# A two-group attention kernel: the end of the first attention reordered, and the group norm and first layer norm of its two groups spread over GpSimd and ScalarE

### Which function is being tuned?

```python
# stage 1: attention over the 256 positions of an image
attn = softmax(q @ k.T / sqrt(32))
out = gamma * (attn @ v) + x
x = group_norm(out, groups=8) * gn_w + gn_b       # 4 channels x 256 positions
# stage 2: tokens, windowed attention
t = x.reshape(B, C, 256).transpose(0, 2, 1)
def _ln_t(v): return (v - mean(v)) / sqrt(var(v) + 1e-5)   # over 32 channels
t = t + window_attention(_ln_t(t))                # windows of 16 tokens, 4 heads
# stage 3: tokens through the top 2 of 8 experts
t = t + experts(_ln_t(t))
```

### What does the change do?

On TensorE, average0 is called for one half of the positions at a time: the first half of group zero goes ahead of turn0(1, 3), the second behind it. norm_gather(0) now stands ahead of prepare_center, the second fill has 4 matmuls and not 8, and ln_var0(0) stands ahead of ln_center0(1). The scaling of scale0[0] moves from ScalarE to VectorE. The three small terms of the group norm of group zero move from VectorE to GpSimd, and its tokens from VectorE to ScalarE. On VectorE norm_aggregate(0) stands ahead of mix_add(1). On ScalarE ln_rsqrt0 is split into its logarithm and its exponential, and the order is square(0), log(0), square(1), exp(0), log(1), exp(1). Declarations of semaphores are left out below.

```diff
@@ -280,8 +281,20 @@
                                    copied[g][:, 3, :].unsqueeze(1).broadcast_to([P, CHUNKS, T]), ALU.mult)\
                     .then_inc(gated3_ready, 1)
 
+            def norm_apply_terms():
+
+                pool.wait_ge(norm_mv_ready, 1)
+                pool.tensor_scalar(norm_mean_w[0][:], norm_mv[0][:, 0:1], gn_w, -1.0, ALU.mult, ALU.mult)\
+                    .then_inc(norm_terms, 1)
+                pool.wait_ge(norm_rstd_ready, 1)
+                pool.tensor_tensor(norm_scale[0][:], norm_rstd[0][:], gn_w, ALU.mult).then_inc(norm_terms, 1)
+                pool.wait_ge(norm_terms, 2)
+                pool.tensor_scalar(norm_neg_shift[0][:], norm_mean_w[0][:], norm_rstd[0][:], gn_b, ALU.mult, ALU.add)\
+                    .then_inc(norm_bias_ready, 1)
+
             widen0(0)
             widen0(1)
+            norm_apply_terms()
             apply_gate3(0)
             apply_gate3(1)
 
@@ -350,16 +363,16 @@
                                                    prob0[g][:, half, b, to * P:(to + 1) * P], ident)
                 last.then_inc(turn0_done[g], 1)
 
-            def average0(g):
+            def average0(g, to):
 
                 pe.wait_ge(turned0_dve[g], TURNED0_ON_DVE[g])
                 if TURNED0_ON_DVE[g] < GB:
                     pe.wait_ge(turned0_act[g], GB - TURNED0_ON_DVE[g])
-                for to in range(HALVES):
-                    for b in range(GB):
-                        last = mm(bank[g][b * C:(b + 1) * C, PV0_BANK, 0:T], v0[g][:, to, b * C:(b + 1) * C],
-                                  prob0_t[g][:, b, to, :], start=(to == 0), stop=(to == HALVES - 1))
-                last.then_inc(pv0_done, 1)
+                for b in range(GB):
+                    last = mm(bank[g][b * C:(b + 1) * C, PV0_BANK, 0:T], v0[g][:, to, b * C:(b + 1) * C],
+                              prob0_t[g][:, b, to, :], start=(to == 0), stop=(to == HALVES - 1))
+                if to == HALVES - 1:
+                    last.then_inc(pv0_done, 1)
 
             def spread0(g):
 
@@ -379,7 +392,7 @@
                     .then_inc(norm_gather_done, 1)
 
             def ln_center0(g):
-                pe.wait_ge(tok_ready, g + 1)
+                pe.wait_ge((tok0_ready, tok_ready)[g], 1)
                 mm(bank[g][:, CENTER_BANK[0], 0:T], center, tok[g][:], start=True, stop=True)\
                     .then_inc(centered_done[0], 1)
 
@@ -552,18 +565,20 @@
             turn0(1, 1)
             spread0(0)
             turn0(1, 2)
-            average0(0)
+            average0(0, 0)
             turn0(1, 3)
+            average0(0, 1)
             spread0(1)
-            average0(1)
+            average0(1, 0)
+            average0(1, 1)
+            norm_gather(0)
             prepare_center()
-            norm_gather(0)
             fill(1, 6)
             norm_gather(1)
-            fill(1, 8)
+            fill(1, 4)
             ln_center0(0)
+            ln_var0(0)
             ln_center0(1)
-            ln_var0(0)
             ln_var0(1)
             project1(0)
             project1(1)
@@ -630,9 +645,9 @@
                 act.wait_ge(turn0_done[g], b + 1)
                 act.activation(prob0_t[g][:, b, :, :], bank[g][:, b, :], ACT.Copy).then_inc(turned0_act[g], 1)
 
-            def scale(g):
-                act.wait_ge(spread0_done, g + 1)
-                act.activation(scale0[g][:], bank[0][:, SPREAD0_BANK[g], 0:T], ACT.Copy, scale=gamma)\
+            def scale1():
+                act.wait_ge(spread0_done, 2)
+                act.activation(scale0[1][:], bank[0][:, SPREAD0_BANK[1], 0:T], ACT.Copy, scale=gamma)\
                     .then_inc(scale0_ready, 1)
 
             def norm_rsqrt(g):
@@ -653,12 +668,17 @@
                                             bias=center_proj[:, P:P + 1])
                 square.then_inc(sq_ready[n], 1)
 
-            def ln_rsqrt0(g):
-                nonlocal steps
+            def norm_apply0():
+                act.wait_ge(norm_bias_ready, 1)
+                act.activation(tok[0][:], mixed[0][:], ACT.Identity, bias=norm_neg_shift[0][:],
+                               scale=norm_scale[0][:]).then_inc(tok0_ready, 1)
+
+            def ln_log0(g):
                 act.wait_ge(var_done[0], g + 1)
-                act.activation(ln_log[g][:], bank[g][:, LN_VAR_BANK, 0:T], ACT.Ln, bias=eps).then_inc(act_step, 1)
-                steps += 1
-                act.wait_ge(act_step, steps)
+                act.activation(ln_log[g][:], bank[g][:, LN_VAR_BANK, 0:T], ACT.Ln, bias=eps).then_inc(log_ready, 1)
+
+            def ln_exp0(g):
+                act.wait_ge(log_ready, g + 1)
                 act.activation(ln_rstd[g][:], ln_log[g][:], ACT.Exp, scale=-0.5).then_inc(rstd_ready, 1)
 
             def token_rsqrt1(g):
@@ -729,17 +749,19 @@
                 softmax0(0, b)
             for b in range(GB):
                 softmax0(1, b)
-            scale(0)
             turned0(1, 2)
             turned0(1, 3)
-            scale(1)
+            scale1()
             norm_rsqrt(0)
             prepared_center()
+            norm_apply0()
             norm_rsqrt(1)
             ln_square(0, 0)
+            ln_log0(0)
             ln_square(1, 0)
-            ln_rsqrt0(0)
-            ln_rsqrt0(1)
+            ln_exp0(0)
+            ln_log0(1)
+            ln_exp0(1)
             queries1(0)
             queries1(1)
             values1(0, 0)
@@ -810,8 +832,13 @@
                 v.reciprocal(inv0[g][:], sum0[g][:]).then_inc(inv0_ready, 1)
 
 
+            def scale_first():
+                dve.wait_ge(spread0_done, 1)
+                v.tensor_scalar(scale0[0][:], bank[0][:, SPREAD0_BANK[0], 0:T], gamma, None, ALU.mult)\
+                    .then_inc(scale0_dve, 1)
+
             def mix_scale(g):
-                dve.wait_ge(scale0_ready, g + 1)
+                dve.wait_ge((scale0_dve, scale0_ready)[g], 1)
                 dve.wait_ge(pv0_done, g + 1)
                 link(g, v.tensor_tensor(attn0[g][:], bank[g][:, PV0_BANK, 0:T], scale0[g][:], ALU.mult))
 
@@ -1055,21 +1082,18 @@
             turned0(1, 0)
             inverse0(1)
             turned0(1, 1)
+            scale_first()
             mix_scale(0)
             mix_add(0)
             norm_stat(0)
             norm_widen(0)
             mix_scale(1)
+            norm_aggregate(0)
             mix_add(1)
             norm_stat(1)
-            norm_aggregate(0)
             norm_widen(1)
-            norm_mean_weight(0)
             norm_aggregate(1)
-            norm_factor(0)
-            norm_shift(0)
             norm_mean_weight(1)
-            norm_apply(0)
             norm_factor(1)
             norm_shift(1)
             norm_apply(1)
```

More of the change, by code:

```diff
@@ L191, in build @@
             sem(n) for n in ("q0_done", "k0_done", "v0_done", "q0_ready", "v0_ready", "pv0_done"))
-        inv0_ready, inv0_wide_ready, spread0_done, scale0_ready = (
-            sem(n) for n in ("inv0_ready", "inv0_wide_ready", "spread0_done", "scale0_ready"))
+        inv0_ready, inv0_wide_ready, spread0_done, scale0_ready, scale0_dve = (
+            sem(n) for n in ("inv0_ready", "inv0_wide_ready", "spread0_done", "scale0_ready", "scale0_dve"))
         norm_wide_ready, norm_gather_done, norm_mv_ready, norm_rstd_ready = (
@@ L197, in build @@
             sem(n) for n in ("tok_ready", "ln_ready", "centered_ready", "token_rstd_ready"))
-        rstd_ready = sem("rstd_ready")
+        rstd_ready, log_ready, norm_terms, norm_bias_ready, tok0_ready = (
+            sem(n) for n in ("rstd_ready", "log_ready", "norm_terms", "norm_bias_ready", "tok0_ready"))
         centered_done, sq_ready, var_done = (
```

### Where does the old version spend its time?

The page is one execution under the profiler, slowest core; times in us unless marked ns, Lnnn a source line. Parts: engine busy times, 40 slices in busy tenths (PEclk is TensorE's granted clock), DMA queues, the critical chain, the costliest instruction groups (busy, mean ns, idle before and its releaser), DMA issues.

```text
span 57.8 us, 1530 instructions
## 1 busy us (share of the span) xinstructions
PE 47.1 (81%) x613; PEld 34.3 (59%) x613; DVE 38.4 (66%) x108; ACT 30.1 (52%) x86; POOL 9.1 (16%) x18
## 2 busy tenths in 40 slices
PE   2989993897898988985766999879999986989610
PEld 1647862694656566525465998558898844463300
DVE  0000649999999497406957999993368997489530
ACT  0803028999796208285794099286751856513000
POOL 3029993002001000000000000000000000086200
PEclk9999999999999999999999999999999999999998
DMA  0653993000000000000000000000000000000022
GB/s 0 153 168 58 378 388 152 0 0 0 0 11 0 0 0 0 0 0 0 0 6 0 17 0 11 0 0 11 0 0 0 0 0 0 0 0 0 0 91 91
DMA packets 1446, 2.22 MB, mean 38 GB/s; under 512 B 160, under 2 KB 1056, under 8 KB 1440
## 3 DMA queue, kind: packets, MB, share of 16 engines
q1 hardware_dynamic: 1152, 1.93, 9.8%
q10 hardware_dynamic: 288, 0.20, 1.1%
HBM read 1.87 MB, written 0.26 MB: 37 GB/s over the span
## 4 chain that ended last, share of the span: by engine, by line
PE 38%; DVE 28%; ACT 18%; DMA 5%; issue 5%; DVEq 0%; ACTq 0%
ACT prob L625 8%; DMA pack_first<-in_pack_first 5%; ACT q L684 5%; PE bank L503 4%; PE bank L360 4%; PE bank L315 3%; PE bank L349 3%; PE bank L465 3%; DVE gated L1027 2%; PE bank L316 2%; DVE prob L911 2%; DVE shifted L898 2%; PE bank L448 2%; PE bank L404 2%; DVE sum L903 2%
## 5 line engine op out<-in xcount | busy, mean ns | idle before, releaser
L279 POOL TENSOR_TENSOR gated<-spread,copied 128x512 f32<-128x512 f32 x2 | 2.6, 1278 | 33.7 <-ACT spread L718 33.7
L625 ACT ACTIVATE prob<-bank,neg_max 128x256 f32<-128x256 f32 x16 | 7.4, 476 | 0.5 <-DVE neg_max L801 0.3
L801 DVE TENSOR_REDUCE neg_max<-bank 128x2 f32<-128x512 f32 x8 | 5.4, 683 | 0.8 <-PE bank L336 0.7
L792 DVE TENSOR_SCALAR q<-bank,pack_first 128x256 f32<-128x256 f32 x2 | 1.0, 484 | 6.4 <-PE bank L316 6.4
L349 PE MATMUL bank<-pack_second,prob 128*128 128x128 f32 x32 | 4.6, 281 | 0.5 <-ACT prob L625 0.5
L1027 DVE TENSOR_TENSOR gated<-bank,copied 128x512 f32<-128x512 f32 x6 | 3.8, 684 | 1.3 <-PE bank L503 1.3
L349 PEld LDWEIGHTS bank<-pack_second,prob 128*128 128x128 f32 x32 | 3.4, 140 | 1.8 <-ACT prob L625 1.0
L806 DVE COPY prob_t<-bank 128x512 f32<-128x512 f32 x6 | 3.9, 667 | 0.0
L434 PE MATMUL bank<-pack_third,ln_out 128*32 128x128 f32 x128 | 3.7, 273 | 0.0
L496 PE MATMUL bank<-centered,pack_fourth 128*128 128x256 f32 x16 | 3.6, 379 | 0.0
L684 ACT ACTIVATE q<-bank 32x256 f32<-32x256 f32 x8 | 3.0, 374 | 1.2 <-PE bank L426 1.0
(11 more groups left out here) (120 smaller groups left out, 104.9 us busy)
## 6 DMA issues: line engine op xcount, KB each, us to landing
pack_third<-in_pack_third SPq DMA_DIRECT2D x1, 624.0 KB, 4.0
pack_second<-in_pack_second SPq DMA_DIRECT2D x1, 337.0 KB, 2.8
pack_fourth<-in_pack_fourth SPq DMA_DIRECT2D x1, 288.0 KB, 4.2
x_in<-in_x SPq DMA_DIRECT2D x2, 128.0 KB, 2.9
out_tokens<-result SPq DMA_DIRECT2D x2, 128.0 KB, 1.7
pack_first<-in_pack_first ACTq DMA_DIRECT2D x1, 132.0 KB, 3.0
pack_fifth<-in_pack_fifth SPq DMA_DIRECT2D x1, 128.0 KB, 3.9
pack_values<-in_pack_values ACTq DMA_DIRECT2D x1, 64.0 KB, 3.1
```

The lines of the kernel that those rows point to most:

```text
L279: pool.tensor_tensor(gated[g][:, 3 * CHUNKS:, :], spread3[g][:], copied[g][:, 3, :].unsqueeze(1).broadcast_to([P, CHUNKS, T]), ALU.mult)\
L625: act.activation(prob0[g][:, half, b, :], bank[g][:, b, half * T:(half + 1) * T], ACT.Exp, bias=neg_max0[g][:, half, b:b + 1], accum_out=s ...
L801: v.tensor_reduce(neg_max0[g][:, :, b], bank[g][:, b, :].rearrange("p (h t) -> p h t", h=HALVES), AX, ALU.max, negate=True).then_inc(max0_ ...
```

### What were the times without the change?

| | before |
|---|---|
| time, median of 3 (lowest, highest) | 59.69 us (59.22, 61.15) |
| the profiled execution, its own time | 59.74 us |
| its span in the profile | 57.8 us |
| granted TensorE clock, mean | 0.996 of full speed |
| busy PE / DVE / ACT / POOL | 47.1 / 38.4 / 30.1 / 9.1 us |
| chain that ended last: PE / DVE / ACT | 38% / 28% / 18% of the span |

### What happened to the run time?

Change in run time: +1.5%.

| | before | after |
|---|---|---|
| median of 20 executions each (lowest, highest) | 59.82 us (58.79, 61.41) | 61.17 us (59.61, 65.92) |
| ratio of after to before, 95% interval | | 1.0146 [1.0099, 1.0194] |
| again, beside three other kernels: median | 59.87 us (35 executions) | 59.45 us (12), ratio 1.000 [0.9952, 1.0048] |
| a third time, alone: median | 59.81 us (17 executions) | 60.04 us (12), ratio 0.9925 [0.9875, 0.9975] |
| the profiled execution, its own time / span | 59.74 / 57.8 us | 59.84 / 57.7 us |

What follows compares the result with a forecast made beforehand. Between 15 and 28 us no engine is full; a chain through group zero's layer norm starts the copies of q. Its sum, 0.15 us, taken as 0.2, gave 59.5 us, 8 times in 10 between 58.9 and 59.9.

Steps and rivals of the forecast that it cites:

- The start of the copies of q sets the end: ScalarE: eight copies of q, started at 27.82 by the chain's end, run back to back for 3.16 us and set the end.
- At the end of the first attention, group one's products 0.4 us earlier and group zero's 0.6 later, with no gain in the end: TensorE: moving half of group zero's products behind the last transpose brings group one's forward about 0.4 us, delays group zero's 0.6.
- VectorE was to work without a gap and group one's statistics to gain 0.1 us: VectorE, after the first attention: no gap, group one's statistics gain 0.1 us, which the fills behind prepare_center take back.
- Group zero's tokens near 22.4, with GpSimd's three steps at about 0.2 us each: Group norm off VectorE: group zero's tokens ready near 22.4, not 23.12, with three GpSimd steps of about 0.2 us each.
- group zero's centring was forecast for 22.85, for the fills: TensorE: group one's gather and four fills hold it until about 22.85, so centring starts 0.3 us earlier than 23.18.
- The variance of group zero ends 0.5 us earlier, once it no longer queues behind group one's centring: Layer norm on TensorE: group zero's variance, no longer behind group one's centring, ends about 0.5 us earlier.
- Group one's centring came at 24.61 where 24.4 was forecast: Layer norm: group one's centring moves from 23.9 to about 24.4, its square to about 25.05, with exp(0) behind that square.
- The exponential of group zero's layer norm at 25.45, not 25.60: ScalarE: exp(0) starts near 25.45 instead of 25.60, a gain of 0.15 us, taken as 0.2 if fills end sooner.
- Group one comes a little later, hidden by the copies: Layer norm's end: group one's normalised tokens come 0.1 us later, hidden by its four later copies of q.

### Why the prediction missed the time and was near in the trace

**The main cause of the measured outcome.** The 1.35 us between the medians of the first comparison (61.17 against 59.82 us) are not in the steps that were changed. From the end of the first softmax to the first copy of q those take 11.12 us in the old kernel and 11.05 or 11.06 in four traces of the changed one, one of them of an execution of 65.31 us. What all five long executions that were traced have (61.69 to 66.68 us, in five different kernels, one of them the old kernel with only four fill matmuls fewer) is one pause of TensorE in average1, the 128 small matmuls of the second attention's product with the values, some 11 us later. It lasts 0.78 to 1.74 us, at one fixed instruction, and the 16 KB instruction transfer before it starts about 3 us late: 6 to 7 us behind its predecessor, where it is 3.5 us in all six short executions. In three of the five the granted clock then fell to half. It accounts for the whole of the execution of 65.31 us. Average1 starts there at 37.88, the centring of the second layer norm at 41.30 and the last result at 60.93; in the execution of 59.84 us they start at 38.54, 40.01 and 55.14. So the pause cost 1.95 us (3.42 against 1.47), the half clock behind it 4.50 us (19.63 against 15.13), and an opening that was 0.66 us shorter took some back: 5.79 us, where the spans differ by 5.8 (63.5 against 57.7). The execution of 61.69 us had a cost of its order besides, told below (0.96 us).

**What is not settled.** Whether the change makes that pause more frequent. In the first comparison 14 of 20 executions of the changed kernel were above 60.5 us and 4 of 20 of the old one, which chance alone would give less than once in 200 times, were the executions independent. In the two later comparisons it was 6 of 24 and 8 of 52. Those first executions left times, spans and mean clocks but no traces of the long ones, so that the pause was in them is argued and not shown. What speaks for it is that the longest opening of any trace, without a pause, makes a span of 58.1 us by my estimate (57.7 with 17.07 less 16.67 added), and the fourteen have spans of 58.7 to 63.8 us; two of them had the mean clock of 0.91 that three of the traced ones have. Nor is it known why even the shorter ones in the first comparison gave 1.0146, where the later ratios were 1.000 and 0.9925. The opening is a rival that no run tested: it varied by 1.29 us between traces (15.78 to 17.07), more than the 0.82 us between the fastest executions of the two kernels (59.61 and 58.79). The position of the instructions was tried as a reason for the pause's frequency and neither shown nor ruled out.

**The start of the copies of q sets the end.** Right within one execution: the copies start 0.09 us earlier (27.73 against 27.82), of which 0.06 us is the stretch itself, and the span is 0.1 us shorter.

**At the end of the first attention, group one's products 0.4 us earlier and group zero's 0.6 later, with no gain in the end.** Group zero's scaling, which waits for its products, came 0.69 us later (18.40 against 17.71). Group one's products gained 0.10 us by the clock of the span (18.84 against 18.94), not 0.4. Their last input was indeed there 0.47 us earlier (18.33 against 18.80), but the matmuls that spread group one's softmax sums, which ran from 18.00 in the old kernel, now stand behind the second half of group zero's products, start at 18.20 and hold TensorE until then. The old kernel, then the changed one:

```profile
18.00 0.61 PE L369 MATMUL bank<-pack_second,inv_wide 128*128 128x128 f32 x4
18.20 0.60 ACT L631 ACTIVATE prob_t<-bank 128x512 f32<-128x512 f32 x1 [0.44 <-PE bank L349]
```

```profile
18.20 0.71 PE L382 MATMUL bank<-pack_second,inv_wide 128*128 128x128 f32 x4
```

VectorE was to work without a gap and group one's statistics to gain 0.1 us: VectorE waited for 0.33 and 0.20 us, and they started 0.12 us later (21.25 against 21.13). The net effect, none, came out by luck: two terms missed and offset each other.

**Group zero's tokens near 22.4, with GpSimd's three steps at about 0.2 us each.** Mis-sized: they took 0.31, 0.19 and 0.33 us, and the tokens on ScalarE 0.60 us where VectorE took 0.41. They were ready at 22.85. It did little harm, since group zero's centring was forecast for 22.85, for the fills, and came at 22.90. The Trainium skill, page "GPSIMD Engine Reference", section "3.1 Elementwise — side-by-side cycle accounting", puts a GpSimd instruction behind two software dispatch hops where VectorE has one; the rows agree in direction, with 0.31 and 0.33 us on GpSimd for one element per partition where VectorE took 0.16 and 0.21 us.

**The variance of group zero ends 0.5 us earlier, once it no longer queues behind group one's centring.** Mis-sized: it started 0.39 us earlier (24.07 against 24.46), and the logarithm that reads it 0.28 us earlier (24.81 against 25.09). Group one's centring came at 24.61 where 24.4 was forecast.

**The exponential of group zero's layer norm at 25.45, not 25.60.** It started at 25.52. The forecast gain of 0.15 us, rounded up to 0.2 in the time, was 0.08 us.

**Group one comes a little later, hidden by the copies.** Right, though by more: the step that writes its normalised tokens started at 27.37 and not at 26.86, 0.5 us and not 0.1, and the eight copies still ran as one block of 3.17 us.

**The step that failed.** The forecast of 59.5 us, 8 times in 10 between 58.9 and 59.9, took the sum of the chain as all that could move the time. It put at nothing, without a reason, what differs between executions of one kernel. The old kernel's own had gone from 59.22 to 61.15 us before the change, which a chain of fixed steps does not do, and the prediction did not ask what that spread was. In its place the traces showed a pause of TensorE of 0.78 to 1.74 us outside the chain that was summed, in three of five followed by a half clock worth 4.50 us, and an opening that varies by 1.29 us, against the 0.06 us that the summed chain moved. The first comparison fell on the upper side of that spread; why it did so for the changed kernel and not for the old one stays open.

**The parts do not add up.** With only the terms of group zero's group norm on GpSimd and its tokens on ScalarE the first copy of q came 0.96 us later, measured from the end of the first softmax (12.08 against 11.12 us). With everything of the change but those two it came 0.34 us later (11.46). With both it came 0.06 us earlier (11.06). Each part needs the other: the early tokens are of use only where the variance of group zero does not queue behind the centring of group one, and that order only pays where group zero is well ahead.

### What carries over to other kernels?

Look at the spread of the kernel's own executions before forecasting an effect of a few tenths of a microsecond, and compare one long execution's trace with a short one's. A pause with no releaser at the same instruction, together with a late instruction transfer, is then seen at once. Measure the changed steps from an instant just ahead of them and not from the start of the span: here that stretch agreed within 0.01 us in traces whose times lay 6 us apart. Repeat a comparison before explaining a difference of 1 to 2% in a kernel of 60 us; this one gave 1.0146, 1.000 and 0.9925. When work moves to another engine, look again at the order of what stands behind it; half of this change cost 1 us where the whole was neutral.

### What did the runs show of the hardware?

- TensorE stopped in a straight line of code, waiting for nothing that the profile shows: 0.78 to 1.74 us in five traced executions, at one place that moved by exactly four matmuls with four fills removed ahead of it, and each time with a late 16 KB instruction transfer. That instruction supply stalled it is inferred from this. In the executions without it 128 matmuls of average1 take 1.54 us without a break.
- The granted clock fell to 0.50 behind a pause of 1.74 us and two of 1.72 us, and did not behind pauses of 0.78 and 1.50 us. What made the difference is not shown. In the first case TensorE had been busy for 1.17 us of 38 to 40 and for 1.07 us of 40 to 42. From the centring behind the pause to the last result it took 19.63 us in each of the three and 15.15 us in the two others, where executions without a pause take 15.12 or 15.13, so the 4.50 us are the clock's and not the pause's:

```profile
38.00:40.00 2.00, 1.17 (x101) 0.95 (x98) 0.86 (x3) 0.99 (x3) 0.00 (x0) 1.00 0.04 8
40.00:42.00 2.00, 1.07 (x30) 0.77 (x31) 0.00 (x0) 0.38 (x1) 0.00 (x0) 1.00 0.00 0
42.00:44.00 2.00, 2.00 (x8) 1.66 (x8) 0.97 (x2) 0.95 (x2) 0.00 (x0) 0.53 0.04 8
```

- The opening varies as well, and not by more waiting. The two executions of the changed kernel below (59.84 us, then 58.95 us) start the first projection at the same 3.55, and the scores 0.80 us apart, because the matmuls between run at different pace, although the granted clock reads full in both:

```profile
4.56 1.06 PE L329 MATMUL bank<-x_in,pack_first 128*128 128x256 f32 x2
5.41 1.06 PE L336 MATMUL bank<-pack_values,x_in 128*128 128x128 f32 x4
6.40 1.24 PE L349 MATMUL bank<-k,q 32*128 32x256 f32 x16
```

```profile
4.35 0.59 PE L329 MATMUL bank<-x_in,pack_first 128*128 128x256 f32 x2
4.78 0.61 PE L336 MATMUL bank<-pack_values,x_in 128*128 128x128 f32 x4
5.60 1.15 PE L349 MATMUL bank<-k,q 32*128 32x256 f32 x16 [0.21 <-DVE q L814]
```

That is 0.8 us of the two spans' difference (57.7 against 56.9), eight times what the change itself moved.
